# Causal attention between two projections: unrolled groups, exponentials over two PSUM banks, and softmax sums that leave TensorE's queue by DMA

### What does this kernel compute?

```python
scores = jnp.einsum('bhqd,bhkd->bhqk', q, k) * scale
scores = jnp.where(causal[None, None], scores, -jnp.inf)
probs = jax.nn.softmax(scores / 0.1, axis=-1)
probs = probs * gate                       # one factor per token
out = jnp.einsum('bhqk,bhkd->bhqd', probs, v)
out = out.transpose(0, 2, 1, 3).reshape(b, s, h)
x = _layernorm(x + (out @ w_out.T + b_out) * 0.1)
```

### Which lines change?

- Attention is unrolled: 32 groups of straight code, no hardware loop.
- The score banks become two slots of two banks. A step of width 512 or 384 is two units of two heads, a narrower one is one unit of four heads, and each unit is one exponential: 20 a group instead of 48.
- Pieces narrower than a bank share one (38 banks of pieces a group instead of 48), run ten units of twenty ahead, and all take their maxima with the custom operation that adds the mask; it delivers the negated maximum.
- The maxima are split in three bf16 parts by GpSimd, with queries on the partitions, transposed together by TensorE into a bank of the pieces, and copied to mT by ScalarE.
- Numerators and sums are no longer transposed. DMAs bring the numerators from oT into attn with features on the partitions, and the sums to DRAM. Once a batch the sums are loaded, inverted by VectorE, stored and loaded spread over the partitions, and GpSimd multiplies them into attn. The last batch's are done in the feed-forward, which takes attn with one copy and no transposes.
- The FP4 rounding of the weights takes 7 steps of 640 columns instead of 28 of 160. The ring of values holds two groups instead of four.

```diff
-WSTEPS = NG * (B - 1)
+WSTEPS = B - 1
...
+EARLY = 10
+BESIDE = [2, 1, 2, 1, 3, 2, 1, 1, 2, 1, 2, 2, 2, 2, 2, 2, 2, 2, 3, 3]
...
-                with sp.Fori(0, B - 1) as b:
-                    for k in range(NG):
-                        maxima(b, k + 1)
-
-                        sp.wait_ge(pv_done, groups(b, k + 1, NSTEP, RING))
-                        load_packed(sp, env, b, k + NG)
-                        load_values(b, k + NG)
...
+                def scatter(G, qc):
+
+                    b, g = divmod(G, NG)
+                    row = 64 * (g % 2)
+                    sp.wait_ge(o_ready, 2 * G + qc + 1)
+                    for j in range(GH):
+                        sp.dma_start(turned_quad(attn[row + HD * j:row + HD * (j + 1)], quad(b, qc), g // 2),
+                                     oT[32 * j:32 * j + HD, qc]).then_inc(o_out[qc], 16)
+                    sp.dma_start(sums_d[G * GH:(G + 1) * GH, qc * QUAD:(qc + 1) * QUAD], oT[HD::32, qc]
+                                 ).then_inc(o_out[qc], 16)
...
-                def turn_sums(b, k, qc, last=False):
-                    pe.wait_ge(o_ready, groups(b, k, 2, qc + 2))
-
-                    pe.wait_ge(attn_ready, groups(b, k, 2, qc + 1))
-                    pe.wait_ge(mT_ready, groups(b, k, 1, qc + (0 if last else 1)))
-                    for t in range(TT):
-                        mm = pe.transpose(MISC[:, t * P:(t + 1) * P], oT[:, qc, t * P:(t + 1) * P], ident[:])
-                    mm.then_inc(oT_ps, 1)
...
+                for G in range(NGROUP):
+                    for u, (s, _) in enumerate(UNITS):
+                        to, es = beside(G, u)
+                        for e in es[:1]:
+                            piece(to, e)
+                        scores(G, u)
+                        for e in es[1:]:
+                            piece(to, e)
+                        if G + 1 < NGROUP and u == NUNIT - EARLY + TURN_SLOT - 1:
+                            turn_maxima(G + 1)
+                        if u + 1 == UNITS_TO[s] and s == SETS[SET_OF[s]][-1]:
+                            if SET_OF[s]:
+                                sums_of(G, SETS[SET_OF[s] - 1])
...
+                    if i >= SLOTS:
+                        pe.wait_ge(exp_done, i - SLOTS + 1)
...
+                    act.wait_ge(st_ps, G * NUNIT + u + 1)
+                    act.activation(pt[:, s % RING, heads[0]:heads[-1] + 1, 0:w], unit(u), ACT.Exp,
+                                   scale=EXP_SCALE).then_inc(exp_done, 1)
...
+                def split_maxima(G):
+
+                    src = mneg[:, G % 2, 0].rearrange("p j t -> p (j t)")
+                    ch = Chain(pool, split_step, 4 * G)
+                    pool.wait_ge(mneg_ready, G + 1)
...
+                    ch.link(pool.tensor_copy(mparts[:, 0], src))
+                    ch.link(pool.tensor_tensor(mrest[:, 0], src, mparts[:, 0], ALU.subtract))
+                    ch.link(pool.tensor_copy(mparts[:, 1], mrest[:, 0]))
+                    ch.link(pool.tensor_tensor(mrest[:, 1], mrest[:, 0], mparts[:, 1], ALU.subtract))
+                    pool.tensor_copy(mparts[:, 2], mrest[:, 1]).then_inc(parts_ready, 1)
...
+                def normalise(i, b, p, qc):
+
+                    dst = turned_quad(attn, quad(b, qc), p)
+                    pool.wait_ge(inv_in, 16 * (i + 1))
+                    pool.tensor_tensor(dst, dst, rs[:], ALU.mult).then_inc(normed, 1)
...
-                    else:
-                        dve.wait_ge(piece_ps, pieces_before(b, k, i + 1))
-                        red = dve.tensor_reduce(dst, src, X, ALU.max)
-                    red.then_inc(piece_max, 1)
...
+                    for j, qt, k0, w, at in PIECES[e]:
+                        mask = future[:, 2 * QUAD - w:] if k0 + w == P * (qt + 1) else future[:, 0:w]
+                        dve.tensor_tensor_reduce(out=masked[:, bank_of(e), at:at + w], in0=MX[bank_of(e)][:, at:at + w],
+                                                 in1=mask, scale=-1.0, scalar=-MASKED, op0=ALU.add, op1=ALU.min,
+                                                 accum_out=mneg[:, G % 2, k0 // QUAD, j, qt:qt + 1]
+                                                 ).then_inc(piece_max, 1)
...
-                        if t == TT - 1 and has(n, 3):
-                            turn_attn(n + 3)
```

More of the change, by code:

```diff
@@ L61, in steps_of_group, with units_of_group, pieces_of_group, fill @@
     return out
-def chunks_of_head():
+def units_of_group():
     out = []
-    for qt in range(KT):
+    for s, (_, _, _, w) in enumerate(STEPS):
+        out += [(s, (0, 1)), (s, (2, 3))] if 2 * w > QUAD else [(s, (0, 1, 2, 3))]
+    return out
+def pieces_of_group():
+    out = []
+    def fill(qt, k0, w):
+        heads = QUAD // w
+        for j0 in range(0, GH, heads):
+            out.append([(j, qt, k0, w, (j - j0) * w) for j in range(j0, j0 + heads)])
+    for qt in reversed(range(KT)):
         n = P * (qt + 1)
         for k0 in range(0, n, QUAD):
-            out.append((qt, k0, min(QUAD, n - k0)))
+            fill(qt, k0, min(QUAD, n - k0))
     return out
+LOADED = 1
 STEPS = steps_of_group()
-CHUNKS = chunks_of_head()
-LOADED = 1
 NSTEP = len(STEPS)
[L78 to L94, removed]
+SETS = [(s,) for s in range(NSTEP)]
+NSET = len(SETS)
+SET_OF = [next(i for i, t in enumerate(SETS) if s in t) for s in range(NSTEP)]
+UNITS = units_of_group()
+NUNIT = len(UNITS)
+UNITS_TO = [max(u for u, (t, _) in enumerate(UNITS) if t == s) + 1 for s in range(NSTEP)]
+PIECES = pieces_of_group()
+NPIECE = len(PIECES)
+OPS_TO = [sum(len(p) for p in PIECES[:e]) for e in range(NPIECE + 1)]
+NOPS = OPS_TO[-1]
+EARLY = 10
+BESIDE = [2, 1, 2, 1, 3, 2, 1, 1, 2, 1, 2, 2, 2, 2, 2, 2, 2, 2, 3, 3]
+assert len(BESIDE) == NUNIT and sum(BESIDE) == NPIECE
+SLOT_AT = [sum(BESIDE[(NUNIT - EARLY + i) % NUNIT] for i in range(n)) for n in range(NUNIT + 1)]
+TURN_SLOT = 3
+TURN_AT = SLOT_AT[TURN_SLOT]
+BANKS = 3
+assert (NPIECE + 1) % BANKS == 0
+def bank_of(e):
+    return (e if e < TURN_AT else e + 1) % BANKS
 def build(nc, x, w_qkT, w_veT, b_qk, b_v, b_ent, ln_g, ln_b, w_outT, b_out, w_gate, w_up, w_down, out):
@@ L114, in build @@
         identb = sb("identb", [P, P], BF16)
-        future = sb("future", [P, QUAD], BF16)
+        future = sb("future", [P, 2 * QUAD], BF16)
         attn = sb("attn", [P, TOK // P, H])
         wraw = sb("wraw", [P, WCOLS])
+        sums = sb("packed_sums", [P, P])
+        o_out = [sem(f"o_out{qc}") for qc in range(2)]
+        sums_in, sums_inv, inv_out = sem("sums_in"), sem("sums_inv"), sem("inv_out")
         env = dict(locals())
@@ L176, in load_packed, with turned_quad, packed, by_feature @@
             sp.dma_start(dst[r * HD:(r + 1) * HD], src).then_inc(env["qk_in"][g], 16)
+def turned_quad(attn, quad, k):
+    return attn[:, quad].rearrange("p t h -> p (t h)")[:, k * QUAD:(k + 1) * QUAD]
+def packed(d, b):
+    return d[b * NH:(b + 1) * NH].rearrange("h (c q) -> (h c) q", q=P)
+def by_feature(d, b, p, qc):
+    n = NH // KH
+    rows = d[b * NH + p * n:b * NH + (p + 1) * n, qc * QUAD:(qc + 1) * QUAD]
+    return rows.rearrange("h (o q) -> h o q", o=1).to_broadcast([n, HD, QUAD])
 STATS = {0: (2, 3), **{n: (n + 3, n + 4) for n in range(1, NQ - 4, 2)}}
@@ L486, in attention @@
     wraw = env["wraw"]
[L487 to L493, removed]
+    qk_d, v_d, sums_d, inv_d = (env[k] for k in ("qk_d", "v_d", "sums_d", "inv_d"))
+    attn, identb, future, sums = (env[k] for k in ("attn", "identb", "future", "sums"))
+    SLOTS, VRING = 2, 2
     with ExitStack() as c:
@@ L550, in attention, with part, chunks @@
         W_DMAS = 5
-        W_SCALES, W_SIZE, W_ROUND = 3, 5, 6
-        def part(b, k):
-            return None if isinstance(b, int) else b * NG + (k - 1)
+        O_DMAS = GH + 1
+        W_GROUP, W_SCALES, W_SIZE, W_ROUND = 2, 0, 6, 8
+        INVERT_AT = 15
+        def part(G):
+            return G // NG if G % NG == W_GROUP and G // NG < WSTEPS else None
+        def chunks(G):
+            b, k = divmod(G, NG)
+            return [(b - 1, k - 1, qc) for qc in range(2)] if b and k in (1, 2) else []
         def blocks(v):
@@ L562, in spread, with beside, bank, unit @@
             return v.rearrange("p (n o) -> p n o", o=1).to_broadcast([P, WB, BLOCK])
[L564 to L594, removed]
+        def beside(G, u):
+            ahead, slot = divmod(u + EARLY, NUNIT)
+            to = G + ahead + 1
+            return (to, range(SLOT_AT[slot], SLOT_AT[slot + 1])) if to < NGROUP else (None, range(0))
+        def bank(u, j):
+            s, heads = UNITS[u]
+            w, i = STEPS[s][3], j - heads[0]
+            per = max(1, QUAD // w) if len(heads) == GH else 1
+            return ST[:, u % SLOTS, i // per, i % per * w:(i % per + 1) * w]
+        def unit(u):
+            s, heads = UNITS[u]
+            w = STEPS[s][3]
+            if len(heads) < GH:
+                return ST[:, u % SLOTS, :, 0:w]
```

(207 more changed lines are left out.)

292 lines of the change are left out of this document (107 added, 185 removed).

### What did one profiled run look like?

One profiled execution on the slowest core, in us unless ns is written; L12 is line 12 of the kernel. 1 busy time (PEld: TensorE's weight loads), 2 busy tenths in 40 slices (PEclk: granted clock), 3 DMA queues, 4 the chain that ended last, 5 costly groups with the idle time before them and its releaser, 6 DMA issues. The chain is left out here.

```text
span 1980.3 us, 39956 instructions
## 1 busy us (share of the span) xinstructions
PE 1860.0 (94%) x10820; PEld 989.0 (50%) x10820; DVE 1532.2 (77%) x4649; ACT 1046.5 (53%) x2217; POOL 553.5 (28%) x589
## 2 busy tenths in 40 slices
PE   7999869999999999999999999968999999999997
PEld 3555324343434344344343444345777777777765
DVE  5665658979878888788787888337888888888875
ACT  3555226767767666667676667733333433443331
POOL 4777600000000000000000000024555555455543
PEclk9999769999999999999999999979999999999998
DMA  5866663444535353525252541010010010001000
GB/s 162 237 207 192 153 112 55 62 58 59 72 46 73 45 72 44 77 40 76 41 76 45 72 59 21 2 40 22 1 43 21 21 37 26 21 21 42 11 11 32
DMA packets 126511, 124.23 MB, mean 63 GB/s; under 512 B 47840, under 2 KB 99168, under 8 KB 126304
## 3 DMA queue, kind: packets, MB, share of 16 engines
q1 hardware_dynamic: 126304, 121.75, 32.4%
HBM read 78.98 MB, written 41.94 MB: 61 GB/s over the span
## 5 line engine op out<-in xcount | busy, mean ns | idle before, releaser
L751 ACT ACTIVATE pt<-st 128x512 f32<-128x512 f32 (+3 forms) x1536 | 661.7, 494 | 384.1 <-PE st L676 297.8
L821 DVE CUSTOM_DVE_ANT_0 masked<-mx,future 128x384 bf16<-128x384 f32 (+3 forms) x1024 | 468.1, 486 | 110.1 <-PE mx L650 106.1
L673 PE MATMUL st<-qp,kp 99*128 99x512 bf16 (+3 forms) x1536 | 506.1, 335 | 31.8 <-issue 27.8
L650 PE MATMUL mx<-kp,qp 96*128 96x512 bf16 (+3 forms) x1536 | 517.8, 342 | 13.0 <-DVEq L925 6.8
L826 DVE TENSOR_REDUCE mxc<-mx 128x1 f32<-128x512 f32 x512 | 318.4, 682 | 62.4 <-PE mx L650 47.7
L691 PE MATMUL oo<-pt,vg 128*32 128x512 f32 (+3 forms) x3072 | 329.3, 501 | 0.2
L673 PEld LDWEIGHTS st<-qp,kp 99*128 99x128 bf16 x1536 | 150.7, 98 | 281.0 <-ACT pt L751 194.6
L650 PEld LDWEIGHTS mx<-kp,qp 96*128 96x128 bf16 x1536 | 152.3, 99 | 213.2 <-DVE mxc L821 71.2
L676 PE MATMUL st<-identb,future 128*128 128x128 bf16 x1024 | 223.0, 224 | 0.0
L800 POOL TENSOR_TENSOR wy<-wraw,winv 128x160 f32<-128x160 f32 x28 | 12.8, 457 | 695.0 <-DVE winv L892 695.0
L1191 PE MATMUL psum<-wdT,hT 128*128 128x256 f32 (+1 forms) x768 | 190.4, 390 | 0.0
(11 more groups left out here) (119 smaller groups left out, 2192.5 us busy)
## 6 DMA issues: line engine op xcount, KB each, us to landing
qk_parts<-parts SPq DMA_DIRECT2D x128, 192.0 KB, 2.9
qp<-qk_parts SPq DMA_DIRECT2D x192, 128.0 KB, 4.2
kp<-qk_parts SPq DMA_DIRECT2D x192, 128.0 KB, 6.8
attn<-in_x SPq DMA_DIRECT2D x16, 512.0 KB, 5.3
v_gated<-vp SPq DMA_DIRECT2D x16, 512.0 KB, 2.8
vraw<-v_gated SPq DMA_DIRECT2D x32, 256.0 KB, 8.3
xres<-in_x SPq DMA_DIRECT2D x16, 512.0 KB, 4.1
out<-x SPq DMA_DIRECT2D x16, 512.0 KB, 3.1
```

The lines of the kernel that those rows point to most:

```text
L650: pe.matmul(MX[i % BANKS][:, 0:w], qp[g][0:ROWS, j, qt * P:(qt + 1) * P], kp[g][0:ROWS, j, k0:k0 + w], start=True, stop=True).then_inc(pie ...
L673: mm = pe.matmul(bank[:, 0:w], kp[g][0:ROWS + MROWS, j, kt * P:(kt + 1) * P], qp[g][0:ROWS + MROWS, j, q0:q0 + w], start=True, stop=not diag)
L751: act.activation(pt[:, s % RING, j, 0:w], ST[i % BANKS][:, 0:w], ACT.Exp, scale=EXP_SCALE).then_inc(exp_done, 1)
L821: red = dve.tensor_tensor_reduce(out=masked[:, i % BANKS, 0:w], in0=src, in1=future[:, QUAD - w:], scale=1.0, scalar=MASKED, op0=ALU.add, ...
```

### What were the times without the change?

| | |
|---|---|
| time, median of 3 runs | 1982.32 us (1978.45 to 1984.39) |
| profiled execution | 1982.15 us, span 1980.3 us |
| mean granted clock of TensorE | 0.964 |
| TensorE matmul busy | 1860.0 us, 94% |
| VectorE busy | 1532.2 us, 77% |
| ScalarE busy | 1046.5 us, 53% |
| GpSimd busy | 553.5 us, 28% |

### Faster or slower?

Run time went down by 4.5%.

The changed kernel took 1892.11 us (median of 4 runs, 1889.43 to 1895.08) beside 1980.38 us for the kernel before (4 runs); the ratio is 0.9553, 95% interval 0.9528 to 0.9577. That is 88 us less, 37 less of a gain than forecast and inside the range.

A forecast was written before the change was run, and what follows sets the result against it. The prediction took TensorE to bound attention. Its terms, 46 (loop) + 31 and 14 (transposes) + 42 (bank waits) - 8 (given back), made 125 us off 1982, so 1857 us, range 1828 to 1900.

The forecast's parts named there:

- The hardware loop: Attention: unrolling removes seven loop edges of 6.5 us each, 3.66 us of it waiting, then slower matmuls; about 46 us.
- The transposes of attention: TensorE's queue in attention: a quad's four transposes, 0.49 us, leave twice a group over 32 groups; 31 us.
- The 0.98 us a group: Attention: queue time of a quad's four transposes, 0.49 us, taken twice in each group.
- The transposes of the feed-forward: TensorE's queue in the feed-forward: eight transposes a tile, 0.87 to 1.04 us, leave 16 times; 14 us.
- The short waits on banks: Attention: two-bank exponentials and less VectorE work shorten TensorE's waits by 1.3 us a group, 42 us; about 8 us given back.
- The chain of maxima through GpSimd: Attention: row maxima pass GpSimd, TensorE, ScalarE and DMAs before the next group may start; about 8 us given back.
- The strongest case for a slower kernel: Attention: maxima chain or instruction fetch holds TensorE over 4 us a group, dropping its clock; about 1995 us; slower 0.04.

### Why was the prediction right, and where its sum was not?

The forecast was 1857 us, 125 us less, within 1828 to 1900; it was 1892 us, 88 us less. The main cause is the hardware loop: writing it out, with nothing else changed, brings 65 of the 88 us. The direction and the bounding engine were right. Of the sum's terms none came out as priced: the loop's was 19 us too small, and the others together were some 56 us too large. That the total lay inside the range is in part luck, as these errors partly cancelled.

- **The hardware loop: named as first term, and sized too low; it is the main cause.** It was priced at 46 us by its edges, seven times 6.5 us. Writing the loop out in the kernel before, with nothing else changed, took 1916.5 us, ratio 0.967 (0.965 to 0.969): 65 of the 88 us. The traces have six edges, each adding about 6 us, 36 us. Most of the rest is inside: a group without an edge took 30.97 us in the loop and 29.98 us in straight code. The missed step was to take the groups between the edges as the speed of straight code. VectorE showed 0.77 us in the loop and 0.61 us in straight code for the same four instructions, with the gap ahead of an operation whose wait is on a register and has an extra instruction behind it, and TensorE's weight loads waited 104.7 us for VectorE with the loop and 37.1 us without. Which of the two makes the gap, and whether it is all of the 1 us a group, stays open. At an edge the trace shows 3.66 us in which TensorE, VectorE, ScalarE and GpSimd all stand nearly still. The Trainium skill, Runtime: NRT & Kernel Launch, section Instruction fetch mechanics, says that a taken branch whose target lies outside the fetched pages stalls until that code has been fetched, and that straight code is streamed; the trace agrees, with 3.66 us at the edge and no such gap in the unrolled code, though it does not name what is waited for.
- **The transposes of attention: right in kind, too large by half.** Forecast 31 us. With four float32 transposes put back twice a group into the changed kernel's TensorE queue it took 1911.3 us, 18 us more by the ratios and 20 us by the group periods. The 0.98 us a group was an upper bound, since part of TensorE's freed time goes to waits for other engines; 0.68 us of 0.88 put back was paid.
- **The transposes of the feed-forward: wrong.** Forecast 14 us, measured none. The feed-forward's gate matmuls span 609.3 us before, 609.2 us after, and 610.1 us with the transposes put back. TensorE looked full there, 298 of 300 us busy, and was; but at each tile's edge a chain through GpSimd and VectorE of 13.7 us ran beside TensorE's 13.9 us, as the traces show at one edge before and after. The step that failed was to take an engine's work off when the chain next in length had not been measured.
- **The short waits on banks: wrong in the main.** Forecast 42 us for fewer exponentials and less for VectorE, 8 us of it given back. With one exponential per head again, 48 a group, the changed kernel took 1892.9 us, as without. The 171 us that TensorE's weight loads had waited for ScalarE did fall to 24, but not for that reason: with 48 exponentials a group it was 27. The wait for VectorE rose from 105 to 192 us, and the length of such waits is not time on the path: with VectorE reading only half of the 512-column blocks the kernel got 16 us shorter, and 171 us of waits still named VectorE. The forecast itself said that these waits were mostly hidden under matmuls, and then priced them all the same. The chain of maxima through GpSimd, which it feared, cost little: TensorE's weight loads waited 4 us for it in all, seven times.
- **What is left.** 65 us for the loop and 18 to 20 us for the transposes leave 3 to 5 us for the rest together: the other division of VectorE's work, the shared banks and the weight rounding in 7 instead of 28 steps. They weren't separated, and the sum takes it that the loop is worth as much in the changed kernel as in the one before. The rounding is now in every fourth group, and such a group takes 30.1 us instead of 28.7, about 10 us over seven groups; before, it was spread over 28. What the larger steps cost was not measured alone.

The strongest case for a slower kernel was that straight code has to be fetched and holds TensorE in each group. With the loop written out no group took over 30.6 us after the first, and the first instruction queue moved 1.20 MB instead of 1.57 MB; in the changed kernel it moved 1.15 MB.

### What carries over to other kernels?

When the bounding engine runs out of a hardware loop, price both the edge and the inside: here the inside was worth about 1 us of a group of 31, and the traces point at the engine that feeds the bounding one. Take a term off the bounding engine only after the chain of waits has been read through the same stretch for the next longest chain; a busy share of 99% does not exclude a tie. Many short waits of the weight loads are no measure of time, whoever they name: test them with a kernel that relieves the engine named.

### What did the runs show of the hardware?

- A loop edge costs more than its stall. At one edge TensorE waited 3.66 us. Then its granted clock was at the lower of its two levels, 0.50 of full speed from 823.8 to 828.3 us, and matmuls of 512 columns took 0.60 us where they take 0.38 us. An estimate from these rows is 3.66 us and half of 4.5 us, 5.9 us; the whole came to 6.0 us over a group without an edge. The mean granted clock in 400 to 1150 us was 0.97 with the loop and 1.00 without it.
- Straight code fetched fewer bytes than the loop: the first instruction queue moved 1.20 MB with the loop written out and 1.57 MB with it.
- The same GpSimd multiplication of 128x704 took 2.29 us where it began (1423.44 us) beside VectorE's operation on 128x1024, and 1.39 us at 1432.90 us. The Trainium skill, SBUF — State Buffer, section SBUF: two separate sides, has a VectorE operation with two SBUF inputs and a GpSimd operation that reads SBUF lock a shared pair of ports against each other for a whole instruction; the longer duration agrees with that, and no run here isolates it.
